# A fused cross-attention and expert feed-forward block: the normalised rows of batches 2 and 3 transposed by a DMA instead of TensorE

## What was changed

For batches 2 and 3 ScalarE and VectorE split `xh2` in SBUF into the pieces of `xh2_hl`, and one DMA that SyncE issues transposes both pieces (1,024 fp16 columns on 128 partitions, 256 KB) into `xT`. The four TensorE transposes of each of these batches are gone. The logits and the first gate and up units of these batches wait for the DMA. In SyncE's order the transfer of batch 2 stands behind the scalar rows of batch 1, that of batch 3 behind those of batch 2. Batches 0 and 1 keep TensorE. The two tiles `xT_hi` and `xT_lo` become one, `xT`, and its readers' indices follow.

```diff
@@ tiles
-        xT_hi, xT_lo = sb("xT_hi", [P, KD, B * L], F16), sb("xT_lo", [P, KD, B * L], F16)
+        xT = sb("xT", [P, B, 2, KD, L], F16)
+        xh2_hl = sb("xh2_hl", [P, 2, KD, TB, P], F16)
...
+PE_TRANSPOSED = 2
@@ SyncE
+            def transpose_x(b):
+
+                sp.wait_ge(s_x2hi, b + 1)
+                sp.wait_ge(s_x2lo, b + 1)
+                if b > PE_TRANSPOSED:
+                    sp.wait_ge(s_x2D, 16 * (b - PE_TRANSPOSED))
+                sp.dma_start(xT[:, b, :, :, :].rearrange("p h k (t n) -> p (h k t) n", n=P),
+                             xh2_hl[:, :, :, :, :].rearrange("p h k t n -> p (h k t n)"), transpose=True
+                             ).then_inc(s_x2D, 16)
...
             scalar_rows(0)
             scalar_rows(1)
+            transpose_x(2)
             store(0)
             scalar_rows(2)
+            transpose_x(3)
             scalar_rows(3)
             store(1)
@@ TensorE
                 if b >= 2:
-                    pe.wait_ge(s_x2lo, b)
+                    pe.wait_ge(s_x2lo, min(b, PE_TRANSPOSED))
+                if b > PE_TRANSPOSED:
+                    pe.wait_ge(s_attTc, b)
...
+            def wait_x(b):
+                if b < PE_TRANSPOSED:
+                    pe.wait_ge(s_x2lo, b + 1)
+                else:
+                    pe.wait_ge(s_x2D, 16 * (b - PE_TRANSPOSED + 1))
+
             def logits(b):
...
-                pe.wait_ge(s_x2lo, b + 1)
+                wait_x(b)
...
             def unit(n, w):
...
                 if n % UNITS == 0:
-                    pe.wait_ge(s_x2lo, b + 1)
+                    wait_x(b)
...
-                if b + 1 < B:
-                    if i == 0:
-                        xh2_transpose(b + 1)
-                    elif i == 1:
+                if b + 1 < B and i:
+                    if i == 1:
                         logits(b + 1)
@@ ScalarE
             def x2_hi(b):
-                act.wait_ge(s_x2T, b + 1)
-                act.copy(xT_hi[:, :, tokens(b)], xh2T_bank(b)[:, :].rearrange("p (k n) -> p k n", k=KD)
-                         ).then_inc(s_x2hi, 1)
+                if b < PE_TRANSPOSED:
+                    act.wait_ge(s_x2T, b + 1)
+                    act.copy(xT[:, b, 0, :, :], xh2T_bank(b)[:, :].rearrange("p (k n) -> p k n", k=KD)
+                             ).then_inc(s_x2hi, 1)
+                else:
+                    act.wait_ge(s_xh2, b + 1)
+                    if b > PE_TRANSPOSED:
+                        act.wait_ge(s_x2D, 16 * (b - PE_TRANSPOSED))
+                    act.copy(xh2_hl[:, 0, :, :, :].rearrange("p k t n -> p t k n"),
+                             xh2[:, span(b), :].rearrange("p t (k n) -> p t k n", k=KD)).then_inc(s_x2hi, 1)
@@ VectorE
             def x2_lo(b):
                 dve.wait_ge(s_x2hi, b + 1)
...
+                else:
+                    hi, lo = (xh2_hl[:, h, :, :, :].rearrange("p k t n -> p t k n") for h in range(2))
+                    dve.tensor_tensor(lo, xh2[:, span(b), :].rearrange("p t (k n) -> p t k n", k=KD), hi, ALU.subtract
+                                      ).then_inc(s_x2lo, 1)
```

More of the change, by code:

```diff
@@ L179, in block_kernel @@
         s_mv2, s_rstd2, s_xh2 = sem("mv2_ready"), sem("rstd2_ready"), sem("xh2_ready")
+        s_x2D = sem("xT_by_dma")
         s_x2T, s_x2hi, s_x2lo = sem("xh2T_ready"), sem("xT_hi_ready"), sem("xT_lo_ready")
@@ L347, in logits @@
                     pe.wait_ge(s_stTc, b)
-                pe.wait_ge(s_x2lo, b + 1)
+                wait_x(b)
                 for t in range(TB):
-                    m = slice(b * L + t * P, b * L + (t + 1) * P)
+                    m = slice(t * P, (t + 1) * P)
                     dst = bank[ROUTE][:, t * E:(t + 1) * E]
                     for k in range(KD):
-                        pe.matmul(dst, xT_lo[:, k, m], gw_lo[:, k, :], start=(k == 0), stop=False)
-                        i = split_mm(dst, xT_hi[:, k, m], xT_lo[:, k, m], gw_hi[:, k, :], gw_lo[:, k, :],
+                        pe.matmul(dst, xT[:, b, 1, k, m], gw_lo[:, k, :], start=(k == 0), stop=False)
+                        i = split_mm(dst, xT[:, b, 0, k, m], xT[:, b, 1, k, m], gw_hi[:, k, :], gw_lo[:, k, :],
                                      False, k == KD - 1)
@@ L416, in chunk_x @@
                 for k in range(KD):
-                    split_mm(dst, w_hi[w][:, k, col], w_lo[w][:, k, col], xT_hi[:, k, tokens(b)],
-                             xT_lo[:, k, tokens(b)], start and k == 0, False)
+                    split_mm(dst, w_hi[w][:, k, col], w_lo[w][:, k, col], xT[:, b, 0, k, :],
+                             xT[:, b, 1, k, :], start and k == 0, False)
             def chunk_soft(n, w, j, stop):
@@ L986, in x2_lo @@
                 dve.wait_ge(s_x2hi, b + 1)
-                dve.tensor_tensor(xT_lo[:, :, tokens(b)], xh2T_bank(b)[:, :].rearrange("p (k n) -> p k n", k=KD),
-                                  xT_hi[:, :, tokens(b)], ALU.subtract).then_inc(s_x2lo, 1)
+                if b < PE_TRANSPOSED:
+                    dve.tensor_tensor(xT[:, b, 1, :, :], xh2T_bank(b)[:, :].rearrange("p (k n) -> p k n", k=KD),
+                                      xT[:, b, 0, :, :], ALU.subtract).then_inc(s_x2lo, 1)
+                else:
+                    hi, lo = (xh2_hl[:, h, :, :, :].rearrange("p k t n -> p t k n") for h in range(2))
+                    dve.tensor_tensor(lo, xh2[:, span(b), :].rearrange("p t (k n) -> p t k n", k=KD), hi, ALU.subtract
+                                      ).then_inc(s_x2lo, 1)
             def logit_max(b):
```

## What the kernel has to compute

```python
# attention: features of ctx, values of layernorm(x)
query = ctx @ Wq.T + bq
key = ctx @ Wk.T + bk
attention = softmax(query @ key^T, axis=-1)                    # (4, 256, 256)
x = x + tanh(g_xattn) * einsum('bln,bmn->blm', layernorm(x), attention)

# experts on h = layernorm(x), 1024 rows of 256; 8 groups (g) of 8 slots
scores = softmax(h @ gate_w.T)                                 # (1024, 64)
w_e = scores where among the top 8 of the row, else 0
flat = w_e[:, inv_map]                                         # (1024, 8, 8)
scalar = flat.sum(-1)
soft = softmax(where(flat == 0, -1e9, flat), axis=-1)
xg = h[:, None, :] + einsum('ngi,ghi->ngh', soft, mask_up_w)
a = silu(xg @ gate_proj_w^T) * (xg @ up_proj_w^T)              # 8 groups of 176
y = einsum('ng,ngh->nh', scalar, a @ down_proj_w^T)
out = x + tanh(g_ffn) * y
```

## Where the time went without the edit

| | before |
|---|---|
| median of 3 runs | 147.45 us (147.03 to 148.38) |
| the profiled execution: time, and span of the core | 147.0 us, 145.2 us |
| granted TensorE clock, mean | 0.995 |
| TensorE matmul busy | 135.0 us, 93% of the span |
| VectorE, ScalarE, GpSimd busy | 86.0, 65.3, 83.2 us |

### Its profile

How to read it: one execution, slowest core, us unless ns; L and a number is a source line. 1 busy time by engine, 2 the same in 40 slices (tenths; PEclk the granted TensorE clock), 3 DMA queues, 4 the chain that set the end, 5 groups by cost and what they waited for, 6 DMA issues and landing times.

```text
span 145.2 us, 3178 instructions
## 1 busy us (share of the span) xinstructions
PE 135.0 (93%) x1202; PEld 115.0 (79%) x1202; DVE 86.0 (59%) x208; ACT 65.3 (45%) x154; POOL 83.2 (57%) x104
## 2 busy tenths in 40 slices
PE   6866798999998999999999999998999999999982
PEld 6645687777886889897788899886888988788861
DVE  0588879868967696944757385367285233422322
ACT  4296753677658541453554342605334415332120
POOL 3785951054999696974546075643654633664570
PEclk9999999999999999999999999999999999999998
DMA  4999980013520002453000013520000256400002
GB/s 108 358 402 403 388 350 7 0 25 123 189 96 0 2 0 32 168 189 108 7 0 0 0 29 110 186 103 0 5 0 4 43 172 219 142 0 0 0 0 72
DMA packets 10927, 14.67 MB, mean 101 GB/s; under 512 B 960, under 2 KB 8480, under 8 KB 10912
## 3 DMA queue, kind: packets, MB, share of 16 engines
q1 hardware_dynamic: 10624, 14.01, 28.0%
q10 hardware_dynamic: 288, 0.46, 1.3%
HBM read 13.06 MB, written 1.41 MB: 100 GB/s over the span
## 4 chain that ended last, share of the span: by engine, by line
PE 70%; ACT 6%; DVE 6%; POOL 5%; DMA 4%; issue 4%; POOLq 1%; SPq 0%; DVEq 0%; ACTq 0%
PE bank L290 17%; PE bank L292 16%; PE bank L291 16%; PE bank L427 5%; PE bank L334 4%; POOL act L857 3%; DMA scal_dram<-scalT 2%; PE bank L485 2%; DMA rows<-scal_dram 2%; PE bank L318 2%; PE bank L311 2%; PE bank L371 2%; PE bank L300 1%; ACT att L597 1%; POOL a_lo L863 1%
## 5 line engine op out<-in xcount | busy, mean ns | idle before, releaser
L857 POOL TENSOR_TENSOR act<-act,rows 128x512 f32<-128x512 f32 (+1 forms) x24 | 28.3, 1181 | 24.2 <-DVE act L1051 22.5
L863 POOL TENSOR_TENSOR a_lo<-act,a_hi 128x512 f16<-128x512 f32 (+1 forms) x24 | 26.1, 1090 | 15.5 <-ACT a_hi L679 15.5
L1047 DVE SCALAR_TENSOR_TENSOR act<-act,bank 128x512 f32<-128x512 f32 (+1 forms) x24 | 15.4, 641 | 32.1 <-ACT act L673 31.8
L679 ACT CAST a_hi<-act 128x512 f16<-128x512 f32 (+1 forms) x24 | 14.0, 583 | 33.6 <-POOL act L857 33.6
L290 PE MATMUL bank<-down_hl,a_hi 128*128 128x256 f16 x88 | 24.0, 273 | 0.5 <-POOL a_lo L863 0.5
L290 PE MATMUL bank<-xT_hi,up_hi 128*128 128x256 f16 x88 | 24.0, 273 | 0.0
L290 PE MATMUL bank<-xT_hi,gate_hi 128*128 128x256 f16 x88 | 24.0, 273 | 0.0
L291 PE MATMUL bank<-xT_lo,up_hi 128*128 128x256 f16 x88 | 24.0, 273 | 0.0
L292 PE MATMUL bank<-xT_hi,up_lo 128*128 128x256 f16 x88 | 24.0, 273 | 0.0
L291 PE MATMUL bank<-xT_lo,gate_hi 128*128 128x256 f16 x88 | 24.0, 273 | 0.0
L292 PE MATMUL bank<-xT_hi,gate_lo 128*128 128x256 f16 x88 | 24.0, 273 | 0.0
(11 more groups left out here) (120 smaller groups left out, 268.4 us busy)
## 6 DMA issues: line engine op xcount, KB each, us to landing
rows<-scal_dram SPq DMA_DIRECT2D x44, 128.0 KB
w<-in_weights SPq DMA_DIRECT2D x8, 352.0 KB, 6.5
tok_sb<-in_tok SPq DMA_DIRECT2D x8, 256.0 KB, 6.6
out<-tok_sb SPq DMA_DIRECT2D x8, 128.0 KB, 1.8
down<-in_downT SPq DMA_DIRECT2D x1, 896.0 KB, 10.3
down<-in_downT SPq DMA_DIRECT2D x1, 512.0 KB, 8.0
tok_sb<-in_tok SPq DMA_DIRECT2D x3, 128.0 KB, 7.8
scal_dram<-scalT SPq DMA_DIRECT2D x4, 88.0 KB
```

The source lines that it names most:

```text
L679: act.copy(a_hi[:, n % A_SLOTS, 0:width(n)], act32[:, n % SLOTS, 0:width(n)]).then_inc(s_ahi, 1)
L857: pool.tensor_tensor(act32[:, n % SLOTS, 0:wide], act32[:, n % SLOTS, 0:wide], by_row, ALU.mult).then_inc(s_a, 1)
L863: pool.tensor_tensor(a_lo[:, n % A_SLOTS, 0:wide], act32[:, n % SLOTS, 0:wide], a_hi[:, n % A_SLOTS, 0:wide], ALU.subtract).then_inc(s_alo, 1)
L1047: dve.scalar_tensor_tensor(act32[:, slot, 0:wide], act32[:, slot, 0:wide], 1.0, bank[GATE[r]][:, 0:wide], ALU.add, ALU.mult).then_inc(s_gp, 1)
```

## Measured

The kernel now needs 7.0% more time.

With the change the kernel takes 158.72 us (157.18 to 159.84, 4 runs), beside 147.85 us before (147.03 to 148.38, 4 runs): a ratio of 1.070, 95% interval 1.064 to 1.077. The profiled execution took 158.59 us with a span of 156.8 us. It is slower by 10.9 us.

The account below looks back on a forecast made before the run. TensorE, working without a gap through batches 1 and 2 of the feed-forward part, was taken as the bound: 147.45 - 1.0 (transposes) + 7.5 + 6 (waits) = 160 us, 8 times in 10 between 151 and 170.

Parts of the forecast that it names:

- The gain: TensorE, batches 2 and 3: removing four fp32 transposes each saves 0.50 us per batch, 1.0 us in all.
- The place of the wait: SyncE's order, batch 2: the transpose stands behind batch 1's eleven scalar-row transfers, whose issues last until 63.59 us.
- the waits are not given back later: TensorE after the logits of batches 2 and 3: no other idle time to trade, so waits lengthen the kernel fully.
- the landing, put 5 us behind the end of the rows' traffic: Batches 2 and 3: transposes land 5 us after the rows end, near 71 for batch 2; TensorE waits 7.5 and 6 us.
- The allowance for short pieces: In each transpose's landing time: 5 us allowed instead of 3.2 at best, as its pieces are shorter than 1 KB rows.
- The term that was left to the range: the clock: TensorE after the waits: a lower clock, covered only by the range, with no size in the sum.
- The strongest rival: DMA engines: transposes overtake the rows, landing within some 2 us of issue; waits 1 to 2 us, kernel 148.5; no separate chance.

## Looking back

### Why the prediction held in its total and missed in two of its terms

**The main cause, stated outright.** TensorE executes in order and has no idle time where the change acts. With the change its logits matmuls of batches 2 and 3 wait for a DMA that lands 4.45 and 3.32 us too late: SyncE issues it 2.9 and 2.1 us after its data is ready, behind eleven scalar-row transfers, and it takes 4.0 and 4.2 us to land, where the readers leave only 2.5 and 3.0 us. Behind each wait the matmuls run for a while at the lower clock, which costs 3.5 us more. The transposes that were removed were worth 1.0 us. Together +10.3 us by the traces, of the 10.9 us by which the kernel went from 147.85 to 158.72 us.

**What came out as forecast.** The gain: the forecast took 0.50 us per batch from the start times of the matmuls, and in the new trace the down matmul follows the unit's last matmul after 0.11 us, where it took 0.60 us before in one batch and 0.54 us in the other. The place of the wait: it stood in SyncE's order behind eleven scalar-row transfers, and the transpose was issued at 65.13 us with its data ready at 62.24. Moving its issue into the middle of the rows, and nothing else, brought the kernel to 150.68 us. That the waits are not given back later also held; the one other wait of TensorE behind them, 0.4 us for the top-8 scores of batch 3, was there before and stayed. With the two transfers added to the kernel before, for nobody to wait on, the time did not change (ratio 0.9997, interval 0.996 to 1.003), so the transfers as such cost less than 0.5 us.

**The step that missed: the landing, put 5 us behind the end of the rows' traffic.** It gave waits of 7.5 and 6 us, 13.5 in all, where 7.8 were measured. In batch 2 the landing came at 69.1 us, about 2 us behind the rows' traffic, whose end would be near 67.1 (an estimate: the 66.2 of the trace before, and the 0.9 us by which this trace runs later there). The 5 us were 1.4 of data, 1.8 that a whole store took, and 1.8 allowed for short pieces. The forecast laid the fixed time of a transfer and its data end to end behind the queue. In these traces most of the fixed time ran while the queue ahead drained. With no rows ahead at all, issue to landing took 3.1 us: 1.2 us before any data, 1.4 us of data, 0.5 us to the signal. With all eleven rows ahead it took 4.0 to 4.2 us, only 1 us more. The allowance for short pieces was wrong too: a plain copy of the same bytes at the same place landed in 3.9 to 4.0 us, and the kernel took 158.56 us with it (one run). For batch 3 the forecast also took a row amiss: 95.6 us is the start of the last of its eight high-piece logits matmuls, and the first logits matmul was due at 95.2. That made the forecast wait 0.4 us too short.

The Trainium skill, "DMA: Bandwidth & Descriptors", section "Anatomy of one DMA — SWDGE (gpsimd) path", splits a transfer that GpSimd issues into about 2.0 us of fixed time and the bytes at 436 GB/s; an estimate by that page for 256 KB is 2.6 us. These transfers, issued by SyncE, took 3.1 us on an empty queue, and the measurement decides.

**The term that was left to the range: the clock.** The forecast named a lower clock after the waits but gave it no place in the sum. The granted clock fell to 0.50 (1.2 GHz) in both holes, after 2.5 us of idleness, and was back at full 4.8 us after work resumed in batch 2 and 2.6 us after in batch 3. That cost 2.3 and 1.2 us. When zero matmuls kept the engine busy during the same waits, the kernel took 155.2 us, 3.5 us less, with a mean clock of 0.996. The Trainium skill, "TensorE: Matmul & The Clock Gate", section "Loop structure matters more than you think", says that in a loop with a long DMA wait before every matmul the matmuls run at the half clock; the trace agrees, and shows it for a single wait of 3.32 us too. Waits of 0.3 to 1.5 us, in the runs with the better order or without rows, left the clock at full.

The two misses have opposite signs: 5.7 us too much for the waits and 3.5 us too little for the clock. The total, 160 forecast and 158.72 measured, owes much of its closeness to that, and that is luck: with the waits right and the clock still left out, the same sum would have given about 154 us.

**The strongest rival**, that the transpose overtakes the rows and each wait is 1 to 2 us with 148.5 us in all, did not come about as the change stands. Its mechanism is near what a better order gives: waits of 0.84 and 1.52 us and 150.68 us, which is still slower than before by 1.8% (interval 1.2 to 2.3%). The traces account for 1.4 us of those 2.8. The profiled run of that kernel was the fastest of its four, 1.0 us below their median; what makes up the rest stays open.

**What could have made the change pay.** Even without any rows ahead the waits were 0.82 and 0.31 us and the kernel took 148.84 us in its one run. From the low piece to the moment when the logits could start it is 2.5 us in batch 2 and 3.0 us in batch 3, and the transfer's own time is 3.1 us. An earlier split of the pieces was not tried. With the change `xh2` was done at 60.20 and 96.34 us, and the cast and the subtraction take 0.62 and 0.69 us, yet the low piece was done only at 62.24 and 99.22, as VectorE, and for batch 3 ScalarE too, had other work in front. Split at once, it could be ready 0.7 and 1.6 us sooner (an estimate from these rows), which is as much as was missing with no rows ahead, or nearly.

### What to carry to other kernels

To move a step from a saturated in-order engine to a DMA, compare two spans before counting the saved work: the slack from the last producer to the first reader, and the time to landing, which is the place in the issuing engine's order, plus the fixed time, plus the data; of a queue ahead only the part that outlasts the fixed time counts. Here 2.5 to 3.0 us of slack stood against 2.1 to 2.9 us in the order and 4 us of transfer, for a gain of 0.5 us a batch. And price a long wait of TensorE with the lower clock behind it: here, behind waits of 3.32 and 4.45 us, it added nearly half as much again as the waits, and behind waits of up to 1.52 us nothing.

### What was not expected of the hardware

- A DMA transpose of 256 KB of fp16 from SBUF to SBUF took no longer than a plain copy of the same size behind the same traffic (4.1 and 4.0 us to landing, one run of the copy). It did hold SyncE's sequencer for 1.3 us instead of 0.54.
- A wait of 4.45 us was followed by 4.8 us at the lower clock, one of 3.32 us by only 2.6 us, though the clock fell after 2.5 us of idleness in both. It also varies between executions: the four runs with the change had a mean granted clock of 0.976, 0.965, 0.957 and 0.957, and spans of 155.4, 156.8, 157.0 and 158.0 us.
- How fast the matmuls of the warm-up run differs from one execution to the next: the first four projection matmuls took between 1.08 and 2.02 us over the eight traces, and four like them 1.03 us later on. The profile's granted clock reads 1.00 there throughout, so the clock as the cause is inferred from durations. The Trainium skill, "TensorE: Matmul & The Clock Gate", section "What's actually happening", says that the point at which the clock rises varies with where the first matmul falls. The traces agree that it varies; what it depends on, no run here shows. What follows starts up to 1.4 us later by it (the second projection's four matmuls at 7.08 to 8.50 us), so two spans are best compared from a point behind the start.
